# Queries in three groups, and half of the expert rows weighted by TensorE at the end

### What does this kernel compute?

```python
x = x + xattn(layernorm(x), ctx)       # x (8, 100, 256), ctx (8, 361, 256)
x = x + ffn(layernorm(x))

def xattn(x1, x2):
    Q, K, V = heads(x1 @ Wq + bq), heads(x2 @ Wk + bk), heads(x2 @ Wv + bv)
    return merge(softmax(Q @ K.T / sqrt(16)) @ V) @ Wo + bo

def ffn(x):                            # 800 tokens
    scores = softmax(x @ router_w)
    sel = top_k(scores + expert_bias, 2)
    routed = sum(scores[t, e] * swiglu(x[t], w1[e], w2[e], w3[e]) for e in sel[t])
    return swiglu(x, sw1, sw2, sw3) + routed
```

### What was edited?

The queries are projected in three groups (batch 0, batches 1 to 3, batches 4 to 7). Batch 0's input is the first load, and its group runs ahead of the first keys. The third group's statistics, transposes, products and cuts are done in the first iteration, and GpSimd makes the cuts. The output bias is computed in that iteration too and is added batch by batch. The order of the loads and stores changes: the stack of the third group is read at the end of iteration 1, behind the context loads. In the first iteration the maxima use two banks. At the end, `yb` is read per pair of batches; for pairs 0 and 2 TensorE multiplies the rows by diagonal matrices of the gates, and VectorE adds the result; for pairs 1 and 3 VectorE weights them as before.

```diff
+        QUERIES = [range(1), range(1, HB), range(HB, B)]
@@ sync engine, start
+            sp.dma_start(x_all[:, 0, :], x[0]).then_inc(d_x[0], 16)
             sp.dma_start(wkv_sb[:, 0, :, :], ...)
             load_ctx(at(0))
-            for first, last in ((0, 96), (96, SQ)):
-                sp.dma_start(x_all[first:last, :, :], ...)
-            sp.dma_start(wkv_sb[:, 1, :, :], ...)
             sp.dma_start(wq_sb[:, :, :], ...)
             ...
             load_ctx(at(1))
+            load_x(1)
+            sp.dma_start(wkv_sb[:, 1, :, :], ...)
+            load_ctx(at(2))
+            load_x(2)
...
             store_k(at(0), 0)
+            stack_k(at(0), 0)
             store_k(at(0), 1)
-            stack_k(at(0), 0)
+            stack_k(at(0), 1)
+            store_k(at(1), 0)
             store_q(0, 0)
-            store_k(at(1), 0)
             store_q(0, 1)
-            stack_k(at(0), 1)
             store_k(at(1), 1)
             stack_q_parts(0)
@@ sync engine, iteration(i)
-                if i.n == 1:
-                    stack_q_parts(1)
                 if i.n + 4 < B:
                     load_ctx(i.plus(4))
+                if i.n == 1:
+                    for m in range(KC):
+                        store_q(1, m)
                 stack_k(i.plus(2), 0)
...
                 stack_k(i.plus(2), 1)
-                if i.n == 0:
-                    for m in range(KC):
-                        store_q(1, m)
+                if i.n == 1:
+                    stack_q_parts(1)
@@ sync engine, end
-            for b in range(B):
-                sp.dma_start(yb[:, b, :, :], ...).then_inc(d_yb[b], 16)
+            for pair in range(B // 2):
+                for first, last in ((0, 96), (96, SQ)):
+                    sp.dma_start(yb[first:last, 2 * pair:2 * pair + 2, :, :]..., ...).then_inc(d_yb[pair], 16)
@@ GpSimd
+            split_k(at(3))
+            for m in range(KC):
+                cut_query(2, m)
+            split_k(at(4))
@@ ScalarE, end
+            for n in range(B // 2):
+                for k in range(TOPK):
+                    b = 4 * (n // 2) + n % 2
+                    ins = act.activation(gated[:, n, k, :], ident[0:SQ, 0:SQ], ACT.Copy, scale=gate12[:, b, k:k + 1])
@@ TensorE, start
             ctx_transposes(at(0))
+            xn_transposes(0)
+            for m in range(KC):
+                query(0, m)
...
             ctx_transposes(at(1))
-            xn_transposes(0)
+            for n in range(G):
+                select_heads(n)
             project_k(at(1), 0)
+            xn_transposes(1)
             for m in range(KC):
-                query(0, m)
+                query(1, m)
             project_k(at(1), 1)
-            ... bias product, xn_transposes(1)
             project_v(at(0))
-            ... select_heads, ctx_transposes(at(2)), query(1, m)
             for h in range(H):
                 max_scores(at(0), h, first_max_banks)
+                if h == 0:
+                    ctx_transposes(at(2))
@@ TensorE, iteration(i)
+                    if g == 1 and i.n == 0:
+                        pe.wait_ge(s_k_ev, 4 * KC)
+                        xn_transposes(2)
+                    if g == 3 and i.n == 0:
+                        bias_product()
+                        pe.wait_ge(s_bias, 1)
+                    if g == 2 and i.n == 0:
+                        for m in range(KC):
+                            query(2, m)
@@ TensorE, end
+            for n in range(B // 4):
+                pe.wait_ge(d_yb[2 * n], 32)
+                for j in range(2):
+                    for k in range(TOPK):
+                        mm = pe.matmul(ht_bank[n][0:SQ, j * D:(j + 1) * D], gated[:, 2 * n + j, k, :], yb[:, 4 * n + j, k, :], ...)
+                mm.then_inc(s_gate_mm, 1)
@@ VectorE, maxima_and_shifts
-                    if h in (3, 6) and b.n == 1:
-                        cut_query(1, h // 3 - 1)
-                    if h == HM and b.n == 2:
-                        link(ve.tensor_tensor(x_all[:, :, :], x_all[:, :, :], out_bias..., ALU.add))
+                    if h == 1 and b.n == 1:
+                        normalise_x(s_xn, 3, QUERIES[2])
+                    if h == 5 and before:
+                        add_bias(b.plus(-2))
@@ VectorE, end
-            for b in range(B):
-                ... weight and add both rows of batch b
+            for n in range(B // 4):
+                ... weight and add both rows of the two batches of pair 2 n + 1
+                ve.wait_ge(s_gate_mm, n + 1)
+                ve.tensor_tensor(x_all[:, 4 * n:4 * n + 2, :], ht_bank[n]..., x_all[:, 4 * n:4 * n + 2, :], ALU.add)
```

More of the change, by code:

```diff
@@ L276, in xattn_ffn @@
         max_banks += [4 + (h - MID.stop) % 2 for h in range(MID.stop, H)]
-        first_max_banks = [4 + h % 2 for h in range(H)]
-        sel_banks = (0, 1, 2, 0)
-        first_mt_bank, *mt_bank = [b[ONES:ONES + PARTS, 0:HM * SQ // 2].bitcast(BF16) for b in (bank[3], bank[7], bank[0])]
+        first_max_banks = [2 + h % 2 for h in range(H)]
+        second_max_banks = [4 + h % 2 for h in range(H)]
+        first_mt_bank, *mt_bank = [b[ONES:ONES + PARTS, 0:HM * SQ // 2].bitcast(BF16) for b in (bank[1], bank[7], bank[0])]
         g_bank = bank[6:8]
@@ L312, in xattn_ffn @@
         s_iota = sem("iota_ready")
-        d_x = sem("x_in")
+        d_x = [sem(f"x_in{i}") for i in range(3)]
         d_wkv = [sem("wk_in"), sem("wv_in")]
@@ L407, in xattn_ffn @@
         d_s = [sem(f"rows_out{i}") for i in range(YB)]
-        d_yb = [sem(f"expert_rows_in{b}") for b in range(B)]
+        d_yb = [sem(f"expert_rows_in{pair}") for pair in range(B // 2)]
         s_first = sem("first_expert_added")
@@ L529, in load_weights, with load_x @@
                     sp.dma_start(dst, w.rearrange("(c p) n -> p c n", p=P)).then_inc(d_w[e], 16)
+            def load_x(g):
+                batches = slice(QUERIES[g][0], QUERIES[g][-1] + 1)
+                for first, last in ((0, 96), (96, SQ)):
+                    sp.dma_start(x_all[first:last, batches, :], x[batches, first:last, :].rearrange("b q d -> q b d")
+                                 ).then_inc(d_x[g], 16)
             def store_rows(batches):
@@ L597, in _ @@
                 sp.wait_ge(d_s[i], 16 * (BLOCKS // YB))
-            for b in range(B):
-                sp.dma_start(yb[:, b, :, :], y_dram[b * SQ * TOPK:(b + 1) * SQ * TOPK, :].rearrange(
-                    "(q k) d -> q k d", k=TOPK)).then_inc(d_yb[b], 16)
-            for b in range(B):
-                sp.wait_ge(s_acc, b + 1)
-                sp.dma_start(out[b], x_all[:, b, :]).then_inc(d_out, 16)
-            sp.wait_ge(d_out, 16 * B)
+            for pair in range(B // 2):
+                for first, last in ((0, 96), (96, SQ)):
+                    sp.dma_start(yb[first:last, 2 * pair:2 * pair + 2, :, :].rearrange("q b k d -> q b (k d)"),
+                                 y_dram[2 * pair * SQ * TOPK:(2 * pair + 2) * SQ * TOPK, :].rearrange(
+                                     "(b q k) d -> q b (k d)", q=SQ, k=TOPK)[first:last, :, :]).then_inc(d_yb[pair], 16)
+            for n in range(B // 4):
+                for j in range(2):
+                    sp.wait_ge(s_acc, 2 * n + j + 1)
+                    sp.dma_start(out[4 * n + 2 + j], x_all[:, 4 * n + 2 + j, :]).then_inc(d_out, 16)
+                sp.wait_ge(s_pair, n + 1)
+                sp.dma_start(out[4 * n:4 * n + 2].rearrange("b q d -> q b d"), x_all[:, 4 * n:4 * n + 2, :]).then_inc(d_out, 16)
+            sp.wait_ge(d_out, 16 * 3 * (B // 4))
         @block.gpsimd
@@ L619, in _, with ones_rows @@
             gp.wait_ge(s_gp, 1)
-            for i in range(2):
+            def ones_rows(i):
                 gp.memset(kst[i][ONES:ROWS, :, :].rearrange("r h t -> r (h t)").bitcast(F32), pair_of_ones).then_inc(s_kones, 1)
-            gp.wait_ge(s_kones, 2)
-            gp.memset(qst[1][ONES:ONES + PARTS, :, :].bitcast(F32), 0.0).then_inc(s_noshift, 1)
-            gp.wait_ge(s_noshift, 1)
             def rstd_of(round_, batches):
@@ L638, in _, with cut_query @@
[L638 to L643, removed]
+            def cut_query(g, m):
+                cols = query_cols(g)
+                gp.wait_ge(s_qf, KC * g + m + 1)
+                gp.tensor_tensor(qr[:, m, cols], qf[:, m, cols], qp[:, 0, m, cols], ALU.subtract).then_inc(s_qcut, 1)
+                gp.wait_ge(s_qcut, 2 * m + 1)
+                gp.tensor_copy(qp[:, 1, m, cols], qr[:, m, cols]).then_inc(s_qcut, 1)
+                gp.wait_ge(s_qcut, 2 * m + 2)
+                gp.tensor_tensor(qp[:, 2, m, cols], qr[:, m, cols], qp[:, 1, m, cols], ALU.subtract).then_inc(s_qp, 1)
@@ new lines, in numbers @@
+            def numbers():
+                gp.iota(count_i[:, :], pattern=[[1, P]], base=0, channel_multiplier=0).then_inc(s_iota, 1)
+                gp.iota(start_i[:, :, :], pattern=[[0, E], [P, VK]], base=0, channel_multiplier=0).then_inc(s_iota, 1)
```

(136 more changed lines are left out.)

139 lines of the change are left out of this document (73 added, 66 removed).

### What did one profiled run look like?

How to read it: one execution, slowest core, us unless ns; L and a number is a source line. 1 busy time by engine, 2 the same in 40 slices (tenths; PEclk the granted TensorE clock), 3 DMA queues, 4 the chain that set the end, 5 groups by cost and what they waited for, 6 DMA issues and landing times.

```text
span 302.3 us, 6537 instructions
## 1 busy us (share of the span) xinstructions
PE 241.2 (80%) x2314; PEld 189.6 (63%) x2314; DVE 202.2 (67%) x548; ACT 147.2 (49%) x335; POOL 136.0 (45%) x142
## 2 busy tenths in 40 slices
PE   1489986789779999999878798876699977998940
PEld 1469666567567777877666575554488756876730
DVE  7865673875936777777986788679645524535586
ACT  5267543639339486675546454642134524525410
POOL 8574150602753218467060569320755574563400
PEclk9999985999899999999999958759789997999985
DMA  6936999677997978759586210400131221330045
GB/s 179 231 96 165 234 130 216 160 212 161 123 193 179 230 170 176 180 136 215 108 215 222 87 48 6 127 0 0 56 87 54 69 87 31 79 96 17 1 153 172
DMA packets 32625, 38.55 MB, mean 128 GB/s; under 512 B 4373, under 2 KB 28961, under 8 KB 32594
## 3 DMA queue, kind: packets, MB, share of 16 engines
q1 hardware_dynamic: 30674, 33.87, 49.7%
q0 software_dynamic: 1920, 4.27, 4.9%
HBM read 29.17 MB, written 9.94 MB: 129 GB/s over the span
## 4 chain that ended last, share of the span: by engine, by line
PE 57%; DVE 18%; DMA 11%; issue 6%; SPq 4%; ACT 3%; POOLq 0%; DVEq 0%
PE bank L1331 13%; DVE negm L1460 6%; PE bank L971 6%; PE bank L1005 5%; DMA kst<-k_parts 4%; PE bank L1354 4%; PE bank L1032 4%; PE bank L994 4%; PE bank L1023 4%; PE bank L1055 3%; DMA bk_col<-in_L_xattn_bk_dram 2%; PE bank L1341 2%; DMA yb<-expert_rows 2%; PE bank L1358 2%; PE bank L1075 2%
## 5 line engine op out<-in xcount | busy, mean ns | idle before, releaser
L1460 DVE TENSOR_REDUCE negm<-bank 100x1 f32<-100x361 f32 x128 | 63.7, 528 | 35.0 <-PE bank L1005 34.6
L781 ACT ACTIVATE probs<-bank 128x400 f32<-128x400 f32 (+1 forms) x96 | 45.5, 509 | 29.7 <-PE bank L1023 28.9
L1005 PE MATMUL bank<-kst,qst 115*100 115x361 bf16 x128 | 37.3, 330 | 9.7 <-DVE negm L1460 6.8
L649 POOL TENSOR_TENSOR kr<-kf,kp 128x362 f32<-128x362 f32 x14 | 12.6, 899 | 52.7 <-ACT kp L756 52.7
L1023 PE MATMUL bank<-qst,kst 115*128 115x100 bf16 (+1 forms) x384 | 33.8, 219 | 2.8 <-ACT qst L772 2.6
L1331 PE MATMUL bank<-w_experts,xTb 128*128 x120 | 33.6, 418 | 0.8 <-issue 0.6
L1023 PEld LDWEIGHTS bank<-qst,kst 115*128 115x128 bf16 (+1 forms) x384 | 26.9, 115 | 10.8 <-ACT qst L772 3.9
L711 POOL DMA_INDIRECT expert_rows<-yr,row_out x20 | 20.1, 1007 | 26.9 <-DVE yr L1718 23.1
L705 POOL DMA_INDIRECT xg<-xn_rows,row_in x20 | 22.0, 1098 | 19.2 <-DVE row_in L1691 13.4
L1698 DVE TENSOR_TENSOR hid<-bank,sil 128x256 f32<-128x256 f32 (+1 forms) x28 | 11.8, 421 | 26.3 <-ACT sil L821 21.3
L821 ACT ACTIVATE sil<-bank 128x256 f32<-128x256 f32 (+1 forms) x28 | 10.8, 386 | 36.6 <-PE bank L1331 29.3
(11 more groups left out here) (190 smaller groups left out, 489.1 us busy)
## 6 DMA issues: line engine op xcount, KB each, us to landing
kst<-k_parts SPq DMA_DIRECT2D x32, 271.5 KB, 4.5
w_experts_raw<-in_L_ffn_w_dram SPq DMA_DIRECT2D x24, 256.0 KB, 4.9
k_parts<-kp SPq DMA_DIRECT2D x14, 271.5 KB, 6.5
cx<-in_ctx_dram SPq DMA_DIRECT2D x8, 256.0 KB, 6.0
yb<-expert_rows SPq DMA_DIRECT2D x8, 200.0 KB
kst<-k_parts SPq DMA_DIRECT2D x16, 90.5 KB, 5.7
qst<-q_parts SPq DMA_DIRECT2D x7, 200.0 KB, 8.2
q_parts<-qp SPq DMA_DIRECT2D x4, 300.0 KB, 4.2
```

Source lines behind the costliest of these rows:

```text
L781: act.activation(probs[g % 2][0:rows, c, :], s_bank[c][0:rows, 0:GQ], ACT.Exp, scale=SCALE).then_inc(s_exp, 1)
L1005: pe.matmul(bank[banks[h]][0:SQ, 0:SK], queries(b, 0, ROWS, h), kst[b.odd][0:ROWS, h, 0:SK], start=True, stop=True).then_inc(s_m_mm, 1)
L1460: ve.tensor_reduce(negm[:, h:h + 1, 0], bank[banks[h]][0:SQ, 0:SK], AX_X, ALU.max, negate=True).then_inc(s_m_rd, 1)
```

### How long did it take before?

| what | value |
|---|---|
| median of 3 runs | 303.55 us |
| the profiled execution's own time | 304.0 us |
| its span in the profile | 302.3 us |
| TensorE busy (matmul) | 241.2 us, 80% |
| VectorE busy | 202.2 us, 67% |
| ScalarE busy | 147.2 us, 49% |
| GpSimd busy | 136.0 us, 45% |
| mean granted TensorE clock | 0.911 of full speed |
| chain that ended last | PE 57%, DVE 18%, DMA 11%, issue 6%, SPq 4%, ACT 3% |

### Did it help?

Change in run time: +1.6%.

The changed kernel takes 310.09 us, the median of 10 runs (306.03 to 312.12), against 303.83 for the kernel before: a ratio of 1.0164, 95% interval 1.0119 to 1.0208. It is slower, clear of the noise, where 8 us less were forecast. (The ratio leaves disturbed runs out, so it is not quite the ratio of the medians.) The profiled execution took 308.16 us, its span 306.4.

A forecast was written before the change was run, and what follows sets the result against it. Up to the third iteration loads and VectorE, not TensorE alone, were taken to hold the kernel; at the end, the last gathered rows. Savings 2 + 2 + 4 - 1.5 + 1.5 = 8 us gave 295.5 us, range 291 to 300.

The forecast's parts named there:

- the wait before the second batch's maxima: TensorE's wait until 49.41 us for the second batch's stacks: first queries' stacking starts only some 2 us sooner, counted as 2.
- The gain of iteration 1: Iteration after the first: context comes ahead of the query stack and the output bias is spread out, 4 us saved.
- 1.5 us of loss: Spread additions cost VectorE about 0.3 us in later iterations, and the first has two reduction banks, not three: minus 1.5.
- a saving of 2 us: First iteration: about 4.6 us of cutting leave VectorE for GpSimd, TensorE gains about 4.7 us of work: net 2.
- The end: 1.5 us: After the last gathered rows: half the batches on TensorE, two pairs and one addition remain behind the copies, about 1.5 saved.
- The slower outcome: First three iterations: third query group's products and GpSimd's cuts delay key parts and stacks, about 307 us; slower, chance 0.08.

### Why was the prediction wrong?

**The main cause: the new order of the first stores and read-backs.** The prediction said that the first queries' stack (their rows, read back from DRAM in seven copies) would start some 2 us sooner, and counted 2 us for the wait before the second batch's maxima. It did not follow the queue that issues that stack, and this step failed: the stack was issued later, and those maxima started only 0.49 us sooner. The sync engine issues in program order, and the change puts the read-back of batch 0's second key half, which must wait until that half's store has landed, ahead of the stores of batch 1's keys and of the first queries. The queue stood still from 21.56 to 26.56 us; the stack was issued at 34.55 instead of 33.32, the key stack behind it at 37.94 instead of 36.73, and TensorE, which reached its first maxima 5.75 us sooner (27.66), waited 7.16 us, to 48.92. With that order alone put back to the old one the changed kernel took 302.14 instead of 310.09 us: 0.9928 instead of 1.0164 of the kernel before, and the runs of the two do not overlap (298.81 to 304.28, 306.03 to 312.12). The second batch's maxima then started at 43.88, and the lead of 5.0 us held to the start of iteration 4, the pass over batch 4 (119.92 instead of 124.94). The other traces agree: over all variants of the changed kernel those maxima start at 48.92 to 50.31 us with the new order (3 traces) and at 43.40 to 45.52 with the old one (3 traces).

So the order is why the kernel became slower and not a little faster. It is not the whole miss: with the old order 302.14 us is still 6.6 over the forecast of 295.5 and outside its range. The rest is in the terms below.

The Trainium skill, "DMA: Bandwidth & Descriptors", section "Two DMAs through the same engine are not ordered", asks that the issuing engine wait for the first transfer's semaphore before it issues a dependent one. The read-backs here do so, and the trace of the changed kernel shows the price: 7.8 us of two such waits on the sync engine, ahead of transfers that needed neither.

The order alone does not cost that much. Put alone into the kernel before, it left the time where it was within the noise (304.91 beside 303.84 us, ratio 1.0007, 0.9959 to 1.0054), and the second batch's maxima came 2.23 us later: there the first queries and batch 1's keys come later, and TensorE lost 2.20 us at that place in any case. Beside early queries it throws away what they gain.

Of the 7.3 us between the spans of the two traces (306.4 with the new order, 299.1 with the old), 5.0 are there at the start of iteration 4. The rest lies after it, where the instructions are the same. From there to the last scatter the eight single traces of this study have 159.7 to 164.7 us, with no relation to the edits, and the changed kernel's 164.7 is the longest. What makes that spread was not tried.

**The gain of iteration 1 came, and was given back.** Forecast were 4 us for bringing the context load ahead of the third queries' stack and for spreading the bias; iteration 1 fell from 21.68 to 16.85 us, 4.83 less. (Which of the two gave it was not tried.) But the stack, 1.4 MB in seven copies, was now read beside the key stacks and first expert weights of iterations 2 and 3, which grew from 16.97 and 16.84 to 18.24 and 19.88 us: 4.31 of the 4.83 gone. The forecast had 1.5 us of loss there, for VectorE's additions and the reduction banks, and did not ask what the moved stack would run into; this step failed too. With the old first order, leaving out six of the seven copies brought both iterations to 16.84 and 16.86 us and the time from 302.14 to 298.61; what was issued behind the stack then landed in 5.5 to 6 us in the median, where it had taken 11 to 14. Reading the stack at the start of iteration 1 instead of at its end only moved the wait, to 2.42 us in iteration 2, and iteration 4 began at 124.80, as before that edit (124.94).

**Iteration 0: a saving of 2 us was forecast, 3.3 were lost.** The prediction took 4.6 us of cuts off VectorE, put 4.7 us of work onto TensorE, and counted a net saving of 2, which these two figures do not give. The cuts did leave VectorE. But the transposes, products and bias of the third group are 0.91, 2.85 and 1.08 us on TensorE, 4.84 in all, while the reductions had kept TensorE waiting only about 3 us there (1.38, 1.48 and 0.19): that is the most that could come back. Those waits fell to 0.57 us, but new ones came, of 1.35 us for ScalarE's copies of a key projection before the third group's transposes and of 0.97 in two others, so that TensorE waited 2.89 us in all, against 3.05. With the old first order, where the 1.35 us are not there and the waits sum to 1.55, the iteration still took 20.53 us against 17.73. The term was mis-sized and came out with the other sign: freeing an engine gained no more than the waits that it caused, and the work put in their place was longer. How much the two reduction banks cost was not tried.

**The end: 1.5 us were forecast, about 1 was lost.** VectorE has less to weight, as forecast, but it waits 2.42 us for a whole pair of batches, where it had weighted three batches before a wait of 0.26, and the last pair's rows land 8.9 us after the first read of the experts' rows is issued, where the prediction went by a copy that had landed 7.0 us after it. So the last addition ends only 0.29 us sooner after that issue (11.41 instead of 11.70); and a store of twice the size comes last (3.15 instead of 2.55 us to the end). From the first read to the end the five traces with the new end have 14.56 to 15.59 us, the three with the old end 13.54 to 14.25. With the old end put back the kernel took 309.42 against 310.09 us, in four runs that lie 6 us apart, so its time does not show it.

**The other side.** The slower outcome was given 8 in 100, by way of a third query group that delays the key parts. The kernel did become slower, but by another way: it was the first group's stack that came late, through the queue, and the third group's stack that crowded the transfers. The third group's products cost their own time in iteration 0, where no wait for a key stack shows.

### What carries over to other kernels?

When a change makes data ready sooner, read the issuing queue next: a read-back that waits for its store to land holds everything behind it, so issue what is ready, or will be first, ahead of it. A load that is moved off a wait runs somewhere else: look at what the transfer engines do in that stretch, and for how long, before the gain is counted. And work taken from a busy engine is worth at most the waits that the engine caused, not its own length.

### What did the runs show of the hardware?

After 7.16 us without work TensorE's granted clock in the changed kernel was 0.50, so 1.2 of 2.4 GHz, and six products of a key projection took 2.25 instead of 1.22 us (the stretch: length, then busy us and instructions of PE, PEld, DVE, ACT and POOL, granted clock, share of the transfer engines, GB/s; and both rows):

```profile
48.00:52.00 4.00, 3.08 (x11) 2.92 (x12) 2.38 (x7) 0.00 (x0) 0.00 (x0) 0.50 1.02 228
```

```profile
33.29 1.22 PE L1035 MATMUL bank<-ct_part,wkv_part 128*128 128x362 f32 x6
...
49.30 2.25 PE L1035 MATMUL bank<-ct_part,wkv_part 128*128 128x362 f32 x6
```

The Trainium skill, "TensorE: Matmul & The Clock Gate", section "What's actually happening", has these two levels, with the lower after idling; the trace agrees. The two key projections right behind the wait lost 1.03 and 0.45 us (2.25 and 1.73, against 1.22 and 1.28 earlier at full clock). But this is no part of the difference between the kernels: in the kernel before, whose wait there is 2.20 us, the same two took 2.25 and 2.11. Nor does the lower level need a long wait: there the granted clock was 0.50 from 44 to 48 us already, of which only the last 0.8 us lie in that wait, after a stretch from 40 to 44 in which TensorE was busy for 2.69 of 4 us.

TensorE also stopped in the middle of a chain of six products that wait for nothing after the first: four of them, 1.41 us of nothing that the profile explains, then two, at 104.82. With the first order put back it was 1.96 us at the same place, and 1.96 with the old end; the other five traces have no such stop. The loads of instructions, which have a queue of their own in the profile (0.02 MB each), differ too: in the three traces with the stop one stands 15.2 to 15.7 us into iteration 2, and TensorE goes on 2.8 to 3.1 us after it; in the other five the one of that stretch stands 7 to 12 us into it. Instructions that come late through full transfer engines would fit this; no run tried it.
